# Sparse mixture: the gating at the head of VectorE's step, weight copies ahead of the silu, and rows and outputs one step further apart

## The chip, the core and the metric

One core of a Trainium2 chip runs the whole kernel. The metric is the device time of one execution in microseconds (us), the median of the runs shown. A profile of one more execution tells what each engine did; its times count from the first instruction of the program.

## What is computed

Four layers run one after the other on x, which has 128 sequences of 64 rows of 128 values (8192 rows). Each layer is a layer norm, a block, and a residual that is added with a gate: an attention of 16 heads onto a context, a mixture of 6 experts, an attention of one head, and a mixture of 8 experts of which each row takes two. The change lies in the last layer, and the reference of that one is this:

```python
logits = jnp.einsum('bsd,de->bse', x, Wg)
top_vals, top_idx = jax.lax.top_k(logits, 2)
probs = jax.nn.softmax(top_vals, axis=-1)
weights = jnp.einsum('bsk,bske->bse', probs, onehot)
for e in range(8):                      # Wg: 128 x 8
    u = jnp.einsum('bsd,dh->bsh', x, W1[e])     # 128 x 256
    v = jnp.einsum('bsd,dh->bsh', x, W2[e])     # 128 x 256
    h = u * jax.nn.sigmoid(u) * v
    y = jnp.einsum('bsh,hd->bsd', h, W3[e])     # 256 x 128
    out = out + y * weights[..., e][..., None]
x = x + jnp.tanh(g_ffn[1]) * out
```

All of it is in float32.

## The kernel before

The first layer runs by itself, up to about 280 us. Layers two, three and the routing of layer four then run over 16 groups of 512 rows as one pipeline written out by hand (`STEPS`). Each engine has its own program; semaphores tie them together, and each engine works strictly in the order that its program has.

The last layer is sparse: every row is sent twice, once for each expert that it chose. GpSimd scatters the normalized rows with indirect DMAs into a table in memory, sorted by expert (`scatter`, line 1115, 8 DMAs of 128 rows for each group). The two halves of the rows have plans of their own, 71 tiles of 128 sorted rows each, 142 tiles in all (`DTILES`). Each engine has a function `sparse(t)`, called for t = 0, 1, 2, ...; one call is one step of that engine. What a step does for which tile is set by `HIDDEN` (2) and `OUT` (4):

- TensorE (`sparse`, from line 1848): the hidden products of tile t - HIDDEN (line 1860: four products of 128 x 128 x 128, each shown as two matmuls, so 8 in the trace), the transpose of tile t's rows (line 1870), the output product of tile t - OUT (line 1879: 4 matmuls in the trace). The last of them raises `ends_mm`.
- ScalarE (from line 1621): the silu of tile t - HIDDEN (line 1629), then the copy of the w1 and w2 of tile t's expert (line 1636) into one of three buffers, `w12`. Tile t's copy overwrites the weights of tile t - 3 and waits for that tile's hidden products.
- VectorE (from line 1365): waits for `ends_mm` of step t, copies tile t's transposed rows out of PSUM (`xT`, line 1372) and the two columns behind each row (line 1373, which frees the row's buffer), gates tile t - HIDDEN (line 1377: silu times the other half of the hidden products, `h_ready`), weighs tile t - OUT with its share (line 1388, `share_ready`), and copies the w3 of tile t's expert (line 1394). From step 108 to step 139 each step also adds a piece of the finished half to X (line 1409).
- GpSimd: `keep_share(t, step)` waits for tile t's share and for TensorE's step `step`, and then scatters the 128 results with an indirect DMA into `contributions` (line 1131). For tiles from 6 on that step is t + OUT + 1 plus a head start that falls from 10 to 0.
- SyncE loads tile t's sorted rows into one of seven buffers as soon as VectorE frees it, and later reads `contributions` back in pairs.

The transposes of tiles 0 to 16 use one PSUM bank, so the transpose of tile t waits there for the copy of tile t - 1; from tile 17 on two banks take turns, and it waits for the copy of tile t - 2 (lines 1864 to 1870). The hidden products alternate between two banks: those of tile m wait for the gating of tile m - 2. The output products do too, and wait for the share of tile w - 2.

The first 16 steps are interleaved by hand with what is left of the routing of groups 13, 14 and 15 (lines 1478 to 1505 on VectorE, 1661 to 1690 on ScalarE, 1905 to 1931 on TensorE). There VectorE's `route1(14)` lies behind its step 3, and `inverse_sums(15)`, the end of the attention of the last group, behind its step 5. After that group's statistics GpSimd makes its deviation and goes on with the scatters of groups 14 and 15 and with the shares (lines 1144 to 1154).

Of the kernel before, what the change touches and what calls it, by code (L numbers as in the profile page):

```python
# [5 lines left out]
ALU = mybir.AluOpType  # L6
ACT = mybir.ActivationFunctionType
# [6 lines left out]
P = 128  # L14
# [19 lines left out]
DTILES = HALVES * HALF_TILES  # L34
# [882 lines left out]
def mixtures_and_attention(nc, sb, psum, sem, c, a, X, dispatch, out):  # L917
# [67 lines left out]
    STEPS = range(G + 3)  # L985

    KH = HID1 // P
    HIDDEN, OUT = 2, 4
    KEEP = 32
    ROWS = 7  # L990
    rows = [sb(f"d_rows{i}", [P, ROW], F32) for i in range(ROWS)]
# [4 lines left out]
    silu = tails[0:2]  # L996
    d_hidden = [b.rearrange("p (k n) -> p k n", k=KH) for b in tails[2:6]]
# [7 lines left out]
    uv, y_bank = bank[0:2], (bank[5], bank[2])  # L1005

    def tr_bank(t):
        return bank[4] if t > 16 and t % 2 else bank[3]
# [3 lines left out]
    hidden_mm, ends_mm, silu_done, h_ready, share_ready = (sem(f"d_{n}") for n in ("hidden_mm", "ends_mm", "silu_done", "h_ready", "share"))  # L1012
# [15 lines left out]
    def store_group(eng, g):  # L1028
        group_added(eng, g)
        eng.dma_start(out.rearrange("(t p) d -> p t d", p=P)[:, bass.ts(g, GT), :], X[:, bass.ts(g, GT), :]).then_inc(stored, 16)  # L1030
# [6 lines left out]
    with nc.Block() as block:  # L1037
# [120 lines left out]
        def _(dve):  # L1158
# [206 lines left out]
            def sparse(t):  # L1365


                dve.wait_ge(ends_mm, t + 1)
                if t < DTILES:
                    if t >= 4:  # L1370
                        dve.wait_ge(hidden_mm, t - 3)
                    dve.tensor_copy(xT[t % 4][:], tr_bank(t)[:, 0:P]).then_inc(d_xT_ready, 1)  # L1372
                    dve.tensor_copy(ends[:, t % KEEP, :], rows[t % ROWS][:, D:ROW]).then_inc(row_read, 1)
                m = t - HIDDEN
                if 0 <= m < DTILES:
                    dve.wait_ge(silu_done, m + 1)
                    dve.tensor_tensor(d_hidden[m % 4].rearrange("p k n -> p (k n)"), silu[m % 2],
                                      uv[m % 2][:, KH * P:2 * KH * P], ALU.mult).then_inc(h_ready, 1)
                w = t - OUT
                if w >= 0:  # L1380
                    dve.wait_ge(row_read, w + 1)
                    if w % 4 == 0:
                        here = slice(w % KEEP, w % KEEP + min(4, DTILES - w))
                        if w >= KEEP:
                            dve.wait_ge(kept[w // 4 % 8], 64 * (w // KEEP))
                        dve.wait_ge(row_read, min(w + 4, DTILES))
                        dve.tensor_copy(token[:, here], ends[:, here, 0])
                    dve.tensor_scalar(shares[w % KEEP], y_bank[w % 2][:, 0:D], ends[:, w % KEEP, 1:2], None,  # L1388
                                      ALU.mult).then_inc(share_ready, 1)
                if t < DTILES:  # L1390
                    if t % 4 == 0:
                        dve.wait_ge(dispatch.planned, 1 if t + 4 <= HALF_TILES else 2)
                        experts[:] = dispatch.four_tiles(mybir.EngineType.DVE, dispatch.tile_expert, t, E1 - 1)
                    dve.tensor_copy(w3[t % 8], c.w3[:, bass.ds(experts[t % 4], 1)].rearrange("p a b d -> p (a b d)")).then_inc(w3_ready, 1)
                g, q = (t - ADDS_AT) // 4, (t - ADDS_AT) % 4
                if 0 <= g < GH:
                    add_piece(g, q // 2, q % 2)
# [5 lines left out]
            def add_piece(g, k, half):  # L1403

                two = slice(g * GT + 2 * half, g * GT + 2 * half + 2)
                dve.wait_ge(pair_loaded[g % 4], 16 * (g // 4) + 16)
                if k == 1:
                    dve.wait_ge(added, 4 * g + half + 1)
                dve.tensor_tensor(X[:, two, :], X[:, two, :], both[g % 4][:, 2 * half:2 * half + 2, k], ALU.add).then_inc(added, 1)
# [104 lines left out]
        def _(act):  # L1514
# [106 lines left out]
            def sparse(t):  # L1621


                m = t - HIDDEN
                if m >= 0:
                    act.wait_ge(hidden_mm, m + 1)
                    if m >= 2:
                        act.wait_ge(h_ready, m - 1)
                    act.activation(silu[m % 2], uv[m % 2][:, 0:KH * P], ACT.Silu).then_inc(silu_done, 1)  # L1629
                if t < DTILES:  # L1630
                    if t % 4 == 0:
                        act.wait_ge(dispatch.planned, 1 if t + 4 <= HALF_TILES else 2)
                        experts[:] = dispatch.four_tiles(mybir.EngineType.Activation, dispatch.tile_expert, t, E1 - 1)
                    if t >= 3:
                        act.wait_ge(hidden_mm, t - 2)
                    act.copy(w12[t % 3][:], c.w12[:, bass.ds(experts[t % 4], 1)].rearrange("d a i h -> d (a i h)")).then_inc(w12_ready, 1)  # L1636
                g = (t - ADDS_AT - 6) // 4
                if (t - ADDS_AT) % 4 == 2 and 0 <= g < GH:
                    store_group(act, g)
# [375 lines left out]
```

## Time and profile before

| what | value |
|---|---|
| median of 3 runs | 832.14 us (831.29 to 833.84) |
| the profiled execution | 830.79 us, of which the span from the first to the last instruction is 829.0 us |
| busy, share of the span | TensorE 91%, VectorE 83%, ScalarE 69%, GpSimd 57% |
| mean granted TensorE clock | 0.965 |
| sparse steps on TensorE | 578.0 to 800.2 us |

The profile has one row for a group of instructions or for a single one; PE is TensorE, PEld its weight loads, DVE VectorE, ACT ScalarE, POOL GpSimd, SP SyncE, and an engine's name with a q behind it its sequencer. L1131 is line 1131 of the kernel. A row of the timeline gives the start, the duration, the engine, the line, what is written and read, the count, and in brackets how long the engine was idle before it and what ended that.

### The profile page before, as it was taken

To read this page: it belongs to the slowest core of one execution; us is meant where nothing else is said; L and a number is where in the kernel's file an instruction comes from. 1 tells how busy PE (TensorE), PEld (TensorE's weight loads), DVE (VectorE), ACT (ScalarE), POOL (GpSimd) and SP (SyncE) were. 2 spreads that over 40 slices of the span, in tenths; PEclk is the share of its full clock that TensorE was granted. 3 is DMA by queue.
4 is the path that set the end of the run, shared out by engine and by line. 5 is a ranking of instruction groups with operands and counts; after the bars stand their busy time and mean duration, and the time that the engine had idled before them with its cause. 6 is when DMAs were issued, how large, how long until landed. Compare 5 with 4: busy or idle time off the path is not lost. (4 is left out here: it accounts for less than half of the span.)

```text
span 829.0 us, 26458 instructions
## 1 busy us (share of the span) xinstructions
PE 757.5 (91%) x8408; PEld 586.2 (71%) x8408; DVE 687.8 (83%) x2993; ACT 571.0 (69%) x1209; POOL 474.0 (57%) x504
## 2 busy tenths in 40 slices
PE   3999999999999997999999999998799999999950
PEld 2566666666666664667767767766799999999950
DVE  3889898898989896888888889977689888889955
ACT  2777777777777764688898888855566666666630
POOL 3445544444555501225777777786577777777770
PEclk9999999999999996999999999989899999999985
DMA  9100001000000003001111111123233443346728
GB/s 248 56 25 26 23 23 43 22 22 22 22 22 22 2 3 65 1 11 36 46 44 57 46 43 56 47 63 84 56 93 96 112 112 98 100 141 203 218 82 304
DMA packets 62213, 57.96 MB, mean 70 GB/s; under 512 B 10321, under 2 KB 52100, under 8 KB 62116
## 3 DMA queue, kind: packets, MB, share of 16 engines
q1 hardware_dynamic: 44547, 34.25, 15.7%
q0 software_dynamic: 8640, 17.84, 6.3%
q10 hardware_dynamic: 8928, 4.70, 2.0%
q8 instruction: 45, 0.74, 0.4%
q14 instruction: 53, 0.43, 0.2%
HBM read 32.74 MB, written 24.02 MB: 68 GB/s over the span
## 5 line engine op out<-in xcount | busy, mean ns | idle before, releaser
L1131 POOL DMA_INDIRECT contributions<-v_heads,d_token x142 | 143.9, 1013 | 43.4 <-issue 20.7
L1860 PE MATMUL bc_bank<-d_xT,d_w 128*128 128x128 f32 x1136 | 152.4, 278 | 0.1
L1115 POOL DMA_INDIRECT sorted_rows<-r_send,r_slots x128 | 126.3, 987 | 44.7 <-issue 39.8
L1860 PEld LDWEIGHTS bc_bank<-d_xT,d_w 128*128 128x128 f32 x1136 | 140.0, 194 | 0.6 <-issue 0.4
L1629 ACT ACTIVATE b_hidden<-bc_bank 128x256 f32<-128x256 f32 x142 | 54.6, 384 | 78.4 <-PE bc_bank L1860 76.7
L494 POOL TENSOR_SCALAR a_k_heads<-a_kT,first 128x512 f32<-128x512 f32 x60 | 93.1, 1570 | 0.8 <-ACT a_kT L547 0.8
L1636 ACT COPY d_w<-w 128x512 f32 x142 | 87.0, 613 | 2.5 <-issue 0.4
L571 ACT ACTIVATE a_probs<-a_scores 128x1024 f32<-128x1024 f32 x64 | 65.6, 1025 | 29.2 <-PE a_scores L673 29.1
L412 DVE TENSOR_REDUCE a_neg_max<-a_scores 128x16 f32<-128x1024 f32 x64 | 78.1, 1221 | 8.6 <-PE a_scores L663 7.0
L578 ACT COPY a_probsT<-a_probsT_bank 128x512 f32<-128x512 f32 x128 | 74.8, 584 | 14.4 <-PE a_probsT_bank L690 13.9
L690 PE MATMUL a_probsT_bank<-first,a_probs 128*128 128x128 f32 x512 | 80.6, 280 | 2.2 <-ACT a_probsT L578 0.3
L409 DVE TENSOR_REDUCE a_denom<-a_probs 128x16 f32<-128x1024 f32 x64 | 77.4, 1209 | 1.7 <-issue 1.3
L663 PE MATMUL a_scores<-a_k_heads,a_qT 32*64 32x256 f32 x1024 | 70.8, 391 | 2.8 <-issue 2.7
L485 POOL TENSOR_TENSOR X<-X,out_bias 128x512 f32 (+1 forms) x16 | 20.3, 1270 | 87.8 <-ACT a_xn L534 85.1
L690 PEld LDWEIGHTS a_probsT_bank<-first,a_probs 128*128 128x128 f32 x512 | 58.3, 143 | 12.5 <-issue 6.0
L1372 DVE COPY d_xT<-bc_bank 128x128 f32<-128x128 f32 x142 | 41.2, 290 | 27.4 <-PE bc_bank L1879 25.0
L1705 PE MATMUL bc_bank<-b_xnT,w 128*128 128x512 f32 x96 | 50.4, 637 | 0.1
L1388 DVE TENSOR_SCALAR v_heads<-bc_bank,d_ends 128x128 f32<-128x128 f32 x142 | 48.9, 345 | 0.5 <-PE bc_bank L1879 0.5
L1756 PE MATMUL bc_bank<-w,b_weighted 128*128 128x128 f32 x384 | 46.8, 278 | 0.0
L663 PEld LDWEIGHTS a_scores<-a_k_heads,a_qT 32*64 32x64 f32 x1024 | 33.1, 132 | 19.4 <-issue 9.5
L1879 PE MATMUL bc_bank<-w_in,b_hidden 128*128 128x128 f32 x288 | 45.0, 280 | 0.5 <-DVE v_heads L1388 0.5
L1756 PEld LDWEIGHTS bc_bank<-w,b_weighted 128*128 128x128 f32 x384 | 44.1, 192 | 0.4
(212 smaller groups left out, 1860.4 us busy)
## 6 DMA issues: line engine op xcount, KB each, us to landing
d_rows<-sorted_rows SPq DMA_DIRECT2D x142, 65.0 KB
X<-in_x SPq DMA_DIRECT2D x16, 256.0 KB, 3.1
b_hidden<-contributions SPq DMA_DIRECT2D x8, 512.0 KB
b_weighted<-contributions SPq DMA_DIRECT2D x8, 512.0 KB
out_x<-X ACTq DMA_DIRECT2D x16, 256.0 KB
ctxT<-in_ctx_T SPq DMA_DIRECT2D x16, 192.0 KB, 3.0
c_ctxT<-in_ctx_T SPq DMA_DIRECT2D x16, 192.0 KB
contributions<-v_heads,d_token POOLq DMA_INDIRECT x142
```

The lines of the kernel that those rows point to most:

```text
L409: dve.reduce_sum(denom[:], probs[u % 2][:].rearrange("p (h k) -> p h k", k=S), AX_X).then_inc(sum_done, 1)
L412: dve.tensor_reduce(neg_max[:], scores[u % 2][:].rearrange("p a (h k) -> p (a h) k", k=S), AX_X, ALU.max, negate=True).then_inc(max_done, 1)
L494: last = pool.tensor_scalar(keys_of_head(par, j), kT[:], c.head_of_group[:, j:j + 1], None, ALU.mult)
L571: act.activation(probs[(u + 1) % 2][:], scores[(u + 1) % 2][:].rearrange("p a n -> p (a n)"), ACT.Exp, scale=SCALE0).then_inc(exp_done, 1)
L578: act.copy(probsT[u % 2][:, half * HU // 2:(half + 1) * HU // 2, :].rearrange("p u q -> p (u q)"), probsT_bank[:]).then_inc(pT_ev, 1)
L663: last = pe.matmul(scores[u % 2][S * b:S * b + S, s, bass.ts(h, 4 * S)], qT[par][rows_in, h, tile, :], k_heads[par][rows_in, tile, h].rear ...
L690: last = pe.transpose(probsT_bank[:, bass.ts(k, P)], probs[u % 2][:, bass.ts(half * HU // 2 + k, P)], c.ident[:])
L1115: pool.indirect_dma_start(dispatch.rows, bass.IndirectOffsetOnAxis(ap=slots[n % 2][:, k, j:j + 1], axis=0), send[n % 2][k][:, j, :], None) ...
L1131: pool.indirect_dma_start(dispatch.contributions, bass.IndirectOffsetOnAxis(ap=token[:, t % KEEP:t % KEEP + 1], axis=0), shares[t % KEEP], ...
L1636: act.copy(w12[t % 3][:], c.w12[:, bass.ds(experts[t % 4], 1)].rearrange("d a i h -> d (a i h)")).then_inc(w12_ready, 1)
L1756: last = pe.matmul(y[:, bass.ts(j, P)], weighted[n % 2][:, k, bass.ts(j, P)], c.w2_0[:, k, :], start=(k == 0), stop=(k == C0 - 1))
L1860: last = pe.matmul(uv[m % 2][:, bass.ts(i, P)], w12[m % 3][:, bass.ts(i, P)], xT[m % 4][:], start=True, stop=True)
```

## The change

`HIDDEN` becomes 3 and `OUT` 5: hidden products, silu and gating come three steps behind the transpose instead of two, and outputs and shares five instead of four. In VectorE's step the gating moves ahead of the `xT` copy. In ScalarE's step the copy of the weights moves ahead of the silu. There is one step more in all.

```diff
-    HIDDEN, OUT = 2, 4
+    HIDDEN, OUT = 3, 5
...
                 dve.wait_ge(ends_mm, t + 1)
+                m = t - HIDDEN
+                if 0 <= m < DTILES:
+                    dve.wait_ge(silu_done, m + 1)
+                    dve.tensor_tensor(d_hidden[m % 4].rearrange("p k n -> p (k n)"), silu[m % 2],
+                                      uv[m % 2][:, KH * P:2 * KH * P], ALU.mult).then_inc(h_ready, 1)
                 if t < DTILES:
                     if t >= 4:
                         dve.wait_ge(hidden_mm, t - 3)
                     dve.tensor_copy(xT[t % 4][:], tr_bank(t)[:, 0:P]).then_inc(d_xT_ready, 1)
                     dve.tensor_copy(ends[:, t % KEEP, :], rows[t % ROWS][:, D:ROW]).then_inc(row_read, 1)
-                m = t - HIDDEN
-                if 0 <= m < DTILES:
-                    dve.wait_ge(silu_done, m + 1)
-                    dve.tensor_tensor(d_hidden[m % 4].rearrange("p k n -> p (k n)"), silu[m % 2],
-                                      uv[m % 2][:, KH * P:2 * KH * P], ALU.mult).then_inc(h_ready, 1)
...
             def sparse(t):
-                m = t - HIDDEN
-                if m >= 0:
-                    act.wait_ge(hidden_mm, m + 1)
-                    if m >= 2:
-                        act.wait_ge(h_ready, m - 1)
-                    act.activation(silu[m % 2], uv[m % 2][:, 0:KH * P], ACT.Silu).then_inc(silu_done, 1)
                 if t < DTILES:
...
                     if t >= 3:
                         act.wait_ge(hidden_mm, t - 2)
                     act.copy(w12[t % 3][:], c.w12[:, bass.ds(experts[t % 4], 1)].rearrange("d a i h -> d (a i h)")).then_inc(w12_ready, 1)
+                m = t - HIDDEN
+                if m >= 0:
+                    act.wait_ge(hidden_mm, m + 1)
+                    if m >= 2:
+                        act.wait_ge(h_ready, m - 1)
+                    act.activation(silu[m % 2], uv[m % 2][:, 0:KH * P], ACT.Silu).then_inc(silu_done, 1)
```

## Rows read from the trace of the kernel before

**Rows 1.** The page: busy time by engine; the scatter of the shares among the groups.

```profile
PE 757.5 (91%) x8408; PEld 586.2 (71%) x8408; DVE 687.8 (83%) x2993; ACT 571.0 (69%) x1209; POOL 474.0 (57%) x504
...
L1131 POOL DMA_INDIRECT contributions<-v_heads,d_token x142 | 143.9, 1013 | 43.4 <-issue 20.7
```

**Rows 2.** Windows: stretch, length, busy (count) of PE, PEld, DVE, ACT, POOL, clock, DMA.

```profile
640.00:660.00 20.00, 20.00 (x181) 20.00 (x181) 16.40 (x73) 12.72 (x28) 15.12 (x17) 1.00 0.42 109
...
760.00:780.00 20.00, 20.00 (x182) 20.00 (x181) 20.00 (x88) 12.70 (x29) 15.69 (x15) 1.00 0.76 219
```

**Rows 3.** The chain of waits: start, length, what.

```profile
805.84 2.22 DMA contributions<-v_heads,d_token
```

**Rows 4.** The timeline of GpSimd, its indirect DMAs.

```profile
597.38 1.06 POOL L1115 DMA_INDIRECT sorted_rows<-r_send,r_slots  x1 [0.53 <-PE bc_bank L1879]
600.64 0.96 POOL L1115 DMA_INDIRECT sorted_rows<-r_send,r_slots  x1 [2.20 <-PE bc_bank L1879]
...
788.46 1.15 POOL L1131 DMA_INDIRECT contributions<-v_heads,d_token  x1 [0.30 <-DVE v_heads L1388]
...
802.05 0.96 POOL L1131 DMA_INDIRECT contributions<-v_heads,d_token  x1 [0.30 <-issue]
...
805.84 0.95 POOL L1131 DMA_INDIRECT contributions<-v_heads,d_token  x1 [0.31 <-issue]
```

**Rows 5.** The timeline at the end: outputs of step 143, share of tile 141.

```profile
798.01 0.61 PE L1879 MATMUL bc_bank<-w_in,b_weighted 128*128 128x128 f32 x4
...
800.25 0.35 DVE L1388 TENSOR_SCALAR v_heads<-bc_bank,d_ends 128x128 f32<-128x128 f32 x1 [0.54 <-PE bc_bank L1879]
```

**Rows 6.** The timeline of one late step, 787.2 to 789.6.

```profile
787.28 0.29 DVE L1372 COPY d_xT<-bc_bank 128x128 f32<-128x128 f32 x1
...
787.56 0.42 DVE L1377 TENSOR_TENSOR b_hidden<-b_hidden,bc_bank 128x256 f32<-128x256 f32 x1
...
787.89 0.35 DVE L1388 TENSOR_SCALAR v_heads<-bc_bank,d_ends 128x128 f32<-128x128 f32 x1
787.98 0.27 PE L1870 MATMUL bc_bank<-first,d_rows 128*128 128x128 f32 x1
...
788.17 0.39 ACT L1629 ACTIVATE b_hidden<-bc_bank 128x256 f32<-128x256 f32 x1 [0.56 <-PE bc_bank L1860]
788.35 0.42 DVE L1409 TENSOR_TENSOR X<-X,b_weighted 128x256 f32<-128x256 f32 x1
...
788.53 1.06 PE L1860 MATMUL bc_bank<-d_xT,d_w 128*128 128x128 f32 x8
788.62 0.62 ACT L1636 COPY d_w<-w 128x512 f32 x1
788.73 0.29 DVE L1372 COPY d_xT<-bc_bank 128x128 f32<-128x128 f32 x1
```

**Rows 7.** The timeline of the first sparse steps, by engine.

```profile
582.04 1.28 ACT L1629 ACT_TABLE_LOAD   x1
...
584.13 0.59 ACT L1586 COPY r_xrT<-bc_pair 128x512 f32<-128x512 f32 x1
...
582.57 1.06 PE L1860 MATMUL bc_bank<-d_xT,d_w 128*128 128x128 f32 x8
...
584.77 1.06 PE L1820 MATMUL bc_bank<-w_route,r_xrT 128*128 128x8 f32 x8 [1.03 <-ACT r_xrT L1586]
...
596.29 0.30 PE L1870 MATMUL bc_bank<-first,d_rows 128*128 128x128 f32 x1 [1.94 <-DVE d_xT L1372]
...
585.93 0.39 DVE L793 MAX8 r_sorted<-bc_bank 128x8 f32<-128x8 f32 x4 [0.27 <-PE bc_bank L1820]
...
587.46 0.19 DVE L1331 TENSOR_TENSOR r_chosen<-r_picks 128x32 bf16<-128x32 f32 x1
...
592.00 0.18 DVE L1163 RECIPROCAL c_rec<-bc_pair 128x4 f32<-128x4 f32 x1
```

**Rows 8.** Windows over the first sparse steps, columns as in rows 2.

```profile
588.00:590.00 2.00, 2.00 (x12) 2.00 (x11) 1.22 (x6) 0.73 (x2) 1.47 (x2) 0.53 0.22 43
```

## The prediction

> **What bounds the kernel now.** I read the page first. TensorE is the busiest engine, GpSimd among the least [rows 1]. The windows make that sharper: from 640 us on TensorE has no idle time at all, 182 matmuls in 20 us at full clock [rows 2]. A step has 13 of them (8 hidden, 1 transpose, 4 output), so it lasts 13 x 20 / 182 = 1.43 us at least; the starts of two hidden groups or two `xT` copies lie 1.45 us apart [rows 6]. So one would say that TensorE sets the end and that only work taken from it counts.
>
> The chain of waits, read next, says otherwise: from its end it goes back through the last additions and the reading of `contributions` to the landing of GpSimd's last indirect DMA, issued at 805.84 [rows 3]. TensorE and VectorE were done with tile 141 at 800.60 [rows 5]. GpSimd's own timeline shows why. From 600.64 to 805.84 it issues 157 indirect DMAs (7 of group 14, 6 shares, 8 of group 15, 136 shares), and before each one but the first of these it was idle for 0.30 to 0.32 us, never longer [rows 4]: that is its own step from one to the next (43.4 us over 142 is 0.31 [rows 1]). It never waits for a share. The DMA at 802.05 is that of tile 138, the fourth from the end; what it must wait for, TensorE's step 143, ended at 798.62 [rows 5]. So GpSimd is 3.43 us late there, and I found no tile with less from tile 6 on.
>
> The sparse stage is therefore a queue on GpSimd: it begins at 600.64, lasts 205.20 + 0.95 = 206.15 us, and 22.2 us of reading back and adding follow, up to 829.0. TensorE runs beside it with **3.4 us of slack**. That is little: both are near the bound, and a change can lose time on either.
>
> **The change, part by part.**
>
> *Steady steps.* Nothing is added on GpSimd or TensorE. ScalarE copies the weights first (0.62), so the silu (0.39) ends about 1.0 us after the hidden products instead of 0.4; TensorE's transpose and outputs take 5 x 0.11 = 0.56 of that, and VectorE, which now has the silu at the head of its queue, starts each step some 0.4 us later. Behind its wait lie the `xT` copy, the freeing of the row buffer, the share and the w3 copy, all shifted alike. VectorE's step takes 788.73 - 787.28 = 1.45 us with the added piece [rows 6]; it is busy for all of 760 to 780, but for 16.40 of 20 before [rows 2]. A constant shift costs it nothing so long as its step fits in 1.45, and the parts are the same. For TensorE, the gating of tile m ends about 1.4 us after its hidden products against 1.3 now, and the bank is wanted again 2.0 after. In these steps the cover is 0.6 us, so I cost them at 0; without it every step would pay. The row loads go out some 0.7 us later, with seven steps (10 us) of buffers: 0. GpSimd's DMAs take 1.15 instead of 0.96 where VectorE adds pieces [rows 4]; the number of those copies and additions doesn't change: 0.
>
> *Where GpSimd's queue begins.* It begins after the statistics of group 15, which follow `inverse_sums(15)` at 592.00. Two things move ahead of that. The silu of tile 0 and its table load (0.39 + 1.28) no longer lie before the copy of the routed rows at 584.13 [rows 7]: up to 1.67 us gained. But VectorE's step 3 now holds the gating of tile 0, whose hidden products run in TensorE's step 3, ending near 583.63; then come the weight copy, the table load and the silu: 583.63 + 0.62 + 1.28 + 0.39 = 585.92. After the gating (0.33), `xT` (0.29) and the w3 copy (some 0.2 of the 0.46 from the share to the added piece [rows 6]) `route1(14)` starts at 586.7, 0.8 us later than its 585.93. It takes 1.72 (587.46 + 0.19 - 585.93 [rows 7]), to 588.5; step 4's gating and `xT` end at 589.1. TensorE's transpose and the first output (0.56) bring it to 589.8 with the hand-overs, and the attention's 8 matmuls to some 590.9. Beside them runs VectorE's step 5 (1.45 - 0.42 = 1.0), its gating some 0.4 late behind a silu: to 591.3. So `inverse_sums(15)` comes at 591.3 instead of 592.00: -0.7. The other end: TensorE has only transposes until 582 and may be at the lower clock in step 3. At 0.53 of the clock it did 12 matmuls in 2 us [rows 8] where it does 18 at full clock [rows 2]; 8 hidden matmuls would take 0.45 more, and those of tiles 1 and 2 would each add to it in part, say 1.2 in all: +0.5. I take **-0.3**, nearer to the gain, as only the first hidden group is on the path for certain.
>
> The clock of 0.53 at 588 to 590, nearly all at the 1.2 GHz level [rows 8], came after TensorE had stood for 1.03 us ahead of 584.77 and done products of only 8 columns [rows 7]. The Trainium skill, "TensorE: Matmul & The Clock Gate", Part 1, says that the throttled clock is the default and that activity releases it. By that rule the emptier steps 0 to 2 cost clock; with the row's timing alone the start moves by -0.7, with the rule by +0.5.
>
> The idle 2.20 us before 600.64 [rows 4] has no cause that I can name: the step that this scatter waits for had ended. I leave it as it is (0); it could go (-2.2), or grow by as much.
>
> *TensorE's slack.* At step 7 TensorE waits for VectorE (1.94 us [rows 7]) and after that hardly ever. At that point it will have done one hidden group and one output less than now: 12 x 0.11 = 1.3 us more are left. On top comes the single transpose bank up to tile 16. The transpose of tile t + 1 waits for the copy of tile t, which now sits behind the gating of tile t - 3. The round: silu queue 0.03, weight copy 0.62, silu 0.39, gating to `xT` 0.33, `xT` 0.29, three hand-overs of about 0.03, and 1.61 from a transpose to the end of the next hidden group (788.53 + 1.06 - 787.98) [rows 6]. That is 3.36 us for two steps instead of 2.90, so 0.23 a step for the nine steps from 8 to 16: 2.1. TensorE ends 3.4 us later, within 0.1 of GpSimd's slack of 3.43. Bounds: 1.3 if routing work hides the waits, which leaves GpSimd's end alone; 1.3 + 9 x 0.43 = 5.2 if every step pays in full, 1.8 more than the slack. I take **+0.3**, as the ends lie on one side.
>
> *Sum.* -0.3 + 0 + 0.3 = 0.0 us on the profiled 830.79. The median of the runs is 1.35 above that execution; I set the forecast against the median: **832.1 us**.
>
> **Rivals.**
>
> *A, the forecast: GpSimd's queue stays the bound.* For it: 157 DMAs without a wait. Against it: slack and loss are nearly equal. Its own range is -1.5 to +1.8, so 830.6 to 833.9. Chance 0.70.
>
> *B, slower: TensorE loses more than GpSimd's slack* in steps 3 to 16, by VectorE's wait for the silu ahead of the `xT` copy. It decides from a loss of 3.4 us on; from there each us adds one to the end. If all 14 steps pay 0.43 (6.0), the pipeline's 1.3 comes on top, and one more stretch at the lower clock like that of 588 to 590 (6 matmuls, 0.7 us, for each 2 us; say twice that), the loss is 8.7, and the end 5.3 later: 837.4. For it: TensorE waits for `xT` already at 596.29 [rows 7], and VectorE is the engine that is never idle late [rows 2]. Against: routing work stands between many of these steps and hides waits. Chance 0.15.
> By the Trainium skill's rule on the clock (the same page and part) B is likelier than these rows alone make it, since every wait of TensorE invites the lower level.
>
> *C, faster: the queue begins earlier.* The idle 2.20 goes and the start gains 0.7: -2.9. TensorE then becomes the bound, at -3.43 plus its loss; with the 1.3 alone that is -2.1, so 830.0; only if the prologue also gives TensorE time does it come near -2.9. Chance 0.15, nearly half of it beyond 0.3%.
>
> That the change doesn't do what it says is part of A: "gating first" doesn't gate earlier, since the silu itself is later, behind the weight copy.
>
> **How the numbers follow.** What a measurement of this kernel can tell from no change is about 0.3%, 2.5 us. All of A is within it, and 0.08 of C; B is beyond it. Same 0.78, faster 0.07, slower 0.15. The range leaves out about 0.1 on each side: 829.3 cuts the outer half of C, 836.0 most of B's upper part.
>
> **What would show it.** Right: GpSimd's timeline without idle time over 0.3 from about 600.3 to its last DMA near 806.5, TensorE's last matmul near 803.6 (800.2 now), VectorE's `xT` copies at 16 and before with TensorE waiting for them, and a smaller lag of GpSimd behind TensorE at the end. Wrong towards B: GpSimd's DMAs released by TensorE or VectorE with gaps over 0.3 after 620. Wrong towards C: the first unbroken scatter before 598.5. The steady step is refuted if TensorE shows under 182 matmuls in 20 us between 640 and 740. The whole is wrong if the last indirect DMA moves and the time doesn't, or the reverse.

## The result and the profile after

The changed kernel takes 836.01 us (median), the kernel before, run beside it, 831.01: a ratio of 1.0062 [1.0047, 1.0077], slower by 5.0 us. That is outside the forecast's bound of 0.3%, on the side of rival B, and 0.01 us above the range.

The profiled execution took 839.37 us with a span of 837.6, which is 8.6 more than before's 829.0. Three stretches make that up. The first sparse transpose starts 5.2 us later (583.24 against 578.01), the sparse stage from there to the end of GpSimd's last indirect DMA takes 3.55 us longer (232.33 against 228.78), and reading back and adding takes 0.2 less. The first part is no work of the change: TensorE ran at the 1.2 GHz level from 567 to 591, after it had stood for 3.17 us ahead of 568.21, which is before any changed instruction. A second profile of the changed kernel (below) starts only 0.95 us late and shows the same 3.55 for the stage. So the stage is what has to be explained.

The page of the changed kernel, busy time by engine and the scatter of the shares:

```profile
PE 763.8 (91%) x8408; PEld 588.8 (70%) x8408; DVE 689.6 (82%) x2993; ACT 568.1 (68%) x1209; POOL 469.5 (56%) x504
...
L1131 POOL DMA_INDIRECT contributions<-v_heads,d_token x142 | 139.2, 980 | 50.7 <-issue 35.9
```

GpSimd is now less busy than in [rows 1] and idle for 7.3 us more ahead of the same 142 DMAs: it waits, where before it only queued.

Windows of the changed kernel (columns as in [rows 2]):

```profile
640.00:660.00 20.00, 20.00 (x182) 20.00 (x181) 16.61 (x77) 12.33 (x29) 15.43 (x16) 1.00 0.36 98
660.00:680.00 20.00, 19.96 (x180) 19.80 (x179) 16.26 (x73) 12.45 (x28) 15.12 (x17) 1.00 0.49 124
...
720.00:740.00 20.00, 19.94 (x179) 19.78 (x178) 16.26 (x72) 12.14 (x28) 15.11 (x17) 1.00 0.36 98
...
760.00:780.00 20.00, 20.00 (x177) 19.85 (x176) 20.00 (x84) 11.84 (x27) 12.60 (x14) 1.00 0.76 217
...
567.00:591.00 24.00, 19.60 (x90) 16.02 (x90) 9.09 (x52) 12.17 (x27) 14.62 (x19) 0.51 0.24 62
591.00:607.00 16.00, 11.76 (x97) 10.90 (x97) 11.33 (x66) 9.06 (x20) 5.91 (x9) 0.99 0.19 44
```

Between 640 and 660 the step is as long as before. From 660 to 680 and from 720 to 740 it is not: 180 and 179 matmuls, where before has 182 in each; the prediction had named fewer than 182 between 640 and 740 as the sign against its steady step. Between 760 and 780, where VectorE adds pieces, TensorE does 177 matmuls instead of the 182 of [rows 2], at full clock.

The chain of waits still goes back to GpSimd's last DMA, as in [rows 3]:

```profile
814.61 2.21 DMA contributions<-v_heads,d_token
```

GpSimd's timeline shows what is new. The 2.20 us ahead of the second scatter of group 14 are there as in [rows 4]; the unbroken queue is not:

```profile
606.54 0.96 POOL L1115 DMA_INDIRECT sorted_rows<-r_send,r_slots  x1 [2.20 <-issue]
...
779.83 0.96 POOL L1131 DMA_INDIRECT contributions<-v_heads,d_token  x1 [0.51 <-issue]
781.42 0.96 POOL L1131 DMA_INDIRECT contributions<-v_heads,d_token  x1 [0.63 <-issue]
785.00 0.96 POOL L1131 DMA_INDIRECT contributions<-v_heads,d_token  x1 [2.62 <-PE bc_bank L1879]
786.26 0.95 POOL L1131 DMA_INDIRECT contributions<-v_heads,d_token  x1 [0.31 <-issue]
...
814.61 0.95 POOL L1131 DMA_INDIRECT contributions<-v_heads,d_token  x1 [0.30 <-issue]
```

Gaps of 0.51 and 0.63 mean that GpSimd has caught up and waits for each share. Then it stands for 2.62 us at 785.00, the DMA of tile 119, and from there on it queues again to the end. VectorE's shares beside it:

```profile
780.27 0.34 DVE L1388 TENSOR_SCALAR v_heads<-bc_bank,d_ends 128x128 f32<-128x128 f32 x1
781.73 0.34 DVE L1388 TENSOR_SCALAR v_heads<-bc_bank,d_ends 128x128 f32<-128x128 f32 x1
...
811.05 0.35 DVE L1388 TENSOR_SCALAR v_heads<-bc_bank,d_ends 128x128 f32<-128x128 f32 x1 [0.54 <-PE bc_bank L1879]
```

The share of tile 118 ends at 780.61 and its DMA starts 0.82 us behind it (781.42). The share of tile 119 ends at 782.07, and its DMA starts 2.93 us behind it, though its input has long been there. I call this distance **GpSimd's lag**. The last share ends at 811.40, so the last DMA lags 3.21; before it was 5.24 (805.84 less 800.60, [rows 5]). The wait named in brackets (a TensorE step) had ended too.

The first sparse steps, by engine:

```profile
568.21 1.11 PE L1798 MATMUL bc_pair<-first,r_send 128*128 128x128 f32 x4 [3.17 <-ACT r_send L275]
...
583.24 0.48 PE L1870 MATMUL bc_bank<-first,d_rows 128*128 128x128 f32 x1
...
588.27 1.92 PE L1860 MATMUL bc_bank<-d_xT,d_w 128*128 128x128 f32 x8
...
602.53 0.30 PE L1870 MATMUL bc_bank<-first,d_rows 128*128 128x128 f32 x1 [2.35 <-DVE d_xT L1377]
...
597.91 0.18 DVE L1163 RECIPROCAL c_rec<-bc_pair 128x4 f32<-128x4 f32 x1
...
601.76 0.42 DVE L1372 TENSOR_TENSOR b_weighted<-b_hidden,bc_bank 128x256 f32<-128x256 f32 x1
602.10 0.28 DVE L1377 COPY d_xT<-bc_bank 128x128 f32<-128x128 f32 x1
...
605.36 0.42 DVE L1372 TENSOR_TENSOR b_hidden<-b_hidden,bc_bank 128x256 f32<-128x256 f32 x1 [0.83 <-ACT b_hidden L1636]
```

`inverse_sums(15)` comes 14.67 us behind the first transpose (597.91 less 583.24), before 13.99 (592.00 [rows 7] less 578.01). VectorE waits for the silu at the head of its step (0.83), and TensorE waits for the `xT` copy behind it (2.35), as in [rows 7] with 1.94.

### The profile page after: what moved, and what is told of

Its sections match the earlier page's. It is cut to its first block and busy times, and to the rows that moved or that the text cites. A ratio compares the mean times of both kernels' runs of the same rounds, so it can differ in the third digit from the quotient of the medians.

```text
span 837.6 us, 26460 instructions
## 1 busy us (share of the span) xinstructions
PE 763.8 (91%) x8408; PEld 588.8 (70%) x8408; DVE 689.6 (82%) x2993; ACT 568.1 (68%) x1209; POOL 469.5 (56%) x504
## 5 line engine op out<-in xcount | busy, mean ns | idle before, releaser
L1131 POOL DMA_INDIRECT contributions<-v_heads,d_token x142 | 139.2, 980 | 50.7 <-issue 35.9
L1372 DVE TENSOR_TENSOR b_hidden<-b_hidden,bc_bank 128x256 f32<-128x256 f32 x72 | 30.1, 418 | 20.6 <-ACT b_hidden L1636 15.2
L1870 PE MATMUL bc_bank<-first,d_rows 128*128 128x128 f32 x142 | 39.7, 280 | 6.8 <-DVE d_xT L1377 6.5
L1394 DVE COPY w_in<-w 128x256 f32 x142 | 45.2, 319 | 0.1
```

The lines of the kernel that those rows point to most:

```text
L1131: pool.indirect_dma_start(dispatch.contributions, bass.IndirectOffsetOnAxis(ap=token[:, t % KEEP:t % KEEP + 1], axis=0), shares[t % KEEP], ...
```

## The experiments

All stage numbers of this table count from the first sparse transpose of the same profile, read off the timelines: the starts of the transposes, the end of the last output, GpSimd's DMAs, and the lag as above. "Steps from 8" is TensorE's time from the ninth transpose to its last output. Ratios are to the kernel before, run beside it.

| kernel | ratio, 95% | steps 8 to 16 | steps from 8 | queue starts | last DMA ends | lag, tile 118 | lag, tile 119 | lag, last tile |
|---|---|---|---|---|---|---|---|---|
| before | 1 | 14.35 | 201.36 | 22.63 | 228.78 | 4.63 | 4.59 | 5.24 |
| after | 1.0062 [1.0047, 1.0077] | 16.43 | 206.87 | 23.30 | 232.33 | 0.82 | 2.93 | 3.21 |
| after_again | 1.0068 [1.0045, 1.0090] | 16.44 | 206.98 | 23.20 | 232.33 | 0.82 | 2.93 | 3.21 |
| depth_only | 1.0020 [1.0005, 1.0035] | 14.36 | 202.87 | 24.27 | 230.26 | 3.12 | 3.33 | 3.98 |
| orders_only | 0.9987 [0.9966, 1.0008] | 14.88 | 201.84 | 23.27 | 226.95 | 3.06 | 3.15 | 2.89 |
| orders_again | 1.0004 [0.9980, 1.0027] | 14.94 | 201.88 | 21.47 | 227.48 | 2.06 | 3.33 | 3.97 |
| depth_gate_first | 1.0023 [1.0005, 1.0042] | 15.27 | 203.56 | 23.37 | 229.82 | 1.67 | 3.33 | 3.97 |
| depth_copy_first | 1.0026 [1.0008, 1.0044] | 14.61 | 203.37 | 22.54 | 228.60 | 1.67 | 3.14 | 4.16 |
| old_order_to_16 | 1.0038 [1.0014, 1.0062] | 14.60 | 203.73 | 23.54 | 231.54 | 0.82 | 2.93 | 4.46 |
| te_late_2 | 0.9999 [0.9983, 1.0014] | 14.33 | 203.31 | 24.12 | 230.95 | 1.68 | 3.33 | 3.98 |
| te_late_5 | 1.0033 [1.0015, 1.0050] | 14.45 | 206.08 | 21.16 | 230.59 | 1.68 | 3.33 | 3.98 |
| pool_nops | 1.0004 [0.9985, 1.0023] | 14.32 | 201.34 | 21.42 | 227.79 | 6.03 | 6.02 | 6.49 |
| before_pool_late | 1.0106 [1.0078, 1.0134] | 14.26 | 201.76 | 26.48 | 232.24 | 8.92 | 8.99 | 9.02 |
| after_pool_late | 1.0058 [1.0037, 1.0080] | 16.37 | 205.73 | 29.99 | 234.42 | 3.11 | 3.19 | 4.47 |
| early_shares | 0.9990 [0.9967, 1.0014] | 14.32 | 201.64 | | 229.97 | 1.22 | 3.34 | 3.98 |

The part ahead of the ninth transpose differs by some microseconds between profiles, whatever the kernel (it took 20.84 us in before and 18.62 in pool_nops, which doesn't touch TensorE), so columns from step 8 on and the lags tell more than the absolute ends.

### Is the slack real? More work on TensorE in the kernel before

Step 20's hidden products are done three times (te_late_2) or six times (te_late_5): 1.8 or 4.5 us more, with nothing else changed.

```diff
-                    for i in range(2 * KH):
-                        last = pe.matmul(uv[m % 2][:, bass.ts(i, P)], w12[m % 3][:, bass.ts(i, P)], xT[m % 4][:], start=True, stop=True)
+                    for i in range(2 * KH * (6 if t == 20 else 1)):
+                        last = pe.matmul(uv[m % 2][:, bass.ts(i % (2 * KH), P)], w12[m % 3][:, bass.ts(i % (2 * KH), P)], xT[m % 4][:], start=True, stop=True)
```

> The kernel before with one delay: in step 20 TensorE does its hidden products three times (the same values), 16 matmuls or 1.8 us more. It measures the slack of TensorE behind GpSimd's queue. Theory P (the slack is 3.4 us, as the prediction had it): nothing changes, GpSimd without gaps, ratio 1.000. Theory C (GpSimd's sequencer stands still for 2.6 us at the share of tile 118 or so, and the lag of GpSimd is what hides it; the true slack is some 0.7 us): a gap of 1 to 2 us opens there and the last indirect DMA comes 0.5 to 1.5 us later relative to the first transpose, ratio 1.001 to 1.002.

> The same with the hidden products of step 20 six times, 40 matmuls or 4.5 us more. Theory P: 4.5 - 3.4 = 1.1 us later, ratio 1.0013. Theory C: GpSimd is released by the shares from the middle of the stage on, its whole stall of 2.6 us shows near tile 118, and the last indirect DMA comes 3 to 4 us later, ratio 1.004 to 1.005.

Measured: 1.8 us cost nothing that can be told (0.9999), 4.5 us cost 0.33% [0.15, 0.50], that is 2.7 us (1.2 to 4.2). GpSimd's timeline of te_late_5 about tile 119:

```profile
773.87 1.13 POOL L1131 DMA_INDIRECT contributions<-v_heads,d_token  x1 [0.30 <-DVE v_heads L1388]
775.32 1.13 POOL L1131 DMA_INDIRECT contributions<-v_heads,d_token  x1 [0.32 <-DVE v_heads L1388]
778.42 0.96 POOL L1131 DMA_INDIRECT contributions<-v_heads,d_token  x1 [1.97 <-DVE v_heads L1388]
```

The gap of the changed kernel is here without the change, at the same tile. And the last lag is 3.98 in both, as in depth_only and early_shares: no run with VectorE's step as it was brings GpSimd nearer than that to the last share. The kernel before has 5.24, so its true slack is 5.24 - 3.98 = **1.26 us**. (With the gating first the last lag is no fixed number: orders_only and orders_again, the same kernel, have 2.89 and 3.97.) By that slack, 4.5 us cost 3.2 and 1.8 cost 0.5, both inside the intervals; by the 3.43 of the prediction they would cost 1.1 and 0, and 1.1 is just below the interval of te_late_5. Counted from the ninth transpose, the last DMA ends 3.47 us later than in before in te_late_5 (its first eight steps took 19.18, before's 20.84: 230.59 - 19.18 against 228.78 - 20.84) and 0.69 later in te_late_2 (22.32).

### What stands at tile 119

GpSimd's sequencer stands for 2.61 us ahead of the DMA of tile 119 in the kernel before too, where GpSimd's DMAs show nothing of it, as the queue is 4.6 us deep there: the share of tile 119 (770.50) ends at 770.84, its DMA starts at 775.43 with the usual gap. The sequencer, which runs ahead of the engine, does show it. Of the waits of GpSimd's program (line 65), 771.3 to 774.0 holds two, one at either end (771.34 and 773.97):

```profile
L65 POOLq EVENT_SEMAPHORE  x2: 17/17/17, 771.3 to 774.0; - x2
...
774.03 1.10 POOL L1131 DMA_INDIRECT contributions<-v_heads,d_token  x1 [0.30 <-DVE v_heads L1388]
775.43 1.12 POOL L1131 DMA_INDIRECT contributions<-v_heads,d_token  x1 [0.31 <-DVE v_heads L1388]
...
770.50 0.34 DVE L1388 TENSOR_SCALAR v_heads<-bc_bank,d_ends 128x128 f32<-128x128 f32 x1
```

This DMA is the 248th indirect one of the program, and the second scatter of group 14, with its 2.20 us, the 114th. Two edits asked whether such a stop goes with the place in the program, or with the count. pool_nops puts 48 empty instructions ahead of group 14's statistics, where GpSimd has time; the extra DMAs repeat the eight scatters of group 4 at step 11, so that each later DMA has a number higher by eight.

```diff
+            for _ in range(48):
+                pool.nop(nofuse=True)
             spread_deviation(ln2, 14)
```

```diff
+                if i == 11:
+                    wait_alone(pool, dispatch.sent[0], 16 * 2 * GT * 3)
+                    for j in range(2 * GT):
+                        pool.indirect_dma_start(dispatch.rows, bass.IndirectOffsetOnAxis(ap=slots[0][:, j // GT, j % GT:j % GT + 1], axis=0),
+                                                send[0][j // GT][:, j % GT, :], None).then_inc(dispatch.sent[0], 16)
                 spread_deviation(ln2, i - 5)
```

> The kernel before with 48 instructions that do nothing in GpSimd's program ahead of the deviation of group 14. It asks where the two stalls of GpSimd's sequencer come from (2.2 us before the second scatter of group 14, 2.6 us at tile 118). If they belong to places in its program (code), they come earlier by 48 instructions: some 8 to 15 indirect DMAs. If they belong to the number of the indirect DMA (the ring of descriptors), they stay at the same DMAs. The first one, moved ahead of the wait for group 15, would be hidden, and the queue begin 2 us earlier.

> The kernel before, with the eight scatters of group 4 done a second time at step 11 of the attention stage (same rows, same places), so that every later indirect DMA has a number higher by eight. GpSimd's stalls were of 2.2 us ahead of the 114th and of 2.6 us at the 248th indirect DMA. Theory (the stall belongs to the count of indirect DMAs): the same two numbers stall, which are now the second scatter of group 13 and the share of tile 111, eight DMAs earlier in the program; the stretch ahead of the second scatter of group 14 loses its 2.2 us, so the unbroken queue can begin up to 2.2 us earlier after the first sparse transpose than the mean of +22.3 us, if GpSimd is not needed during group 13; the time falls by 0 to 2.2 us, as TensorE's slack allows. Rival (the stall belongs to the place in the program or to what runs beside it): both stalls stay at the second scatter of group 14 and the share of tile 119, and the time stays, or rises if the eight DMAs (8 times 1.26 us) delay the attention stage.

> The same eight repeated scatters in the changed kernel. Theory (count): the stalls sit at the second scatter of group 13 and at the share of tile 111; the bound there is the shares, not the queue's start, so the time stays within 1 us of the changed kernel's 1.006 times the kernel before, unless the earlier stall at tile 111 leaves GpSimd time to catch up. Rival (place): the stall of 2.6 us stays at the share of tile 119 and the time stays at 1.006.

pool_nops moved neither stop. Nor does either go with the loading of code: no packets of the kind "instruction" moved between 782.2 and 784.7 in the changed kernel (tile 119) or between 597.1 and 600.3 in extra_dmas_before (the first stop), though in before some did during the first.

The eight DMAs delay the attention stage (the first sparse transpose starts 17.3 us later in extra_dmas_before, and the ratios are 1.0169 [1.0143, 1.0196] and 1.0302 [1.0273, 1.0331]), so their times say nothing on the end. GpSimd's timeline of extra_dmas_before does: second scatter of group 13, first two of group 14, tile 119.

```profile
600.53 0.97 POOL L1115 DMA_INDIRECT sorted_rows<-r_send,r_slots  x1 [2.20 <-issue]
...
616.64 1.06 POOL L1115 DMA_INDIRECT sorted_rows<-r_send,r_slots  x1 [0.51 <-PE bc_bank L1884]
618.00 0.96 POOL L1115 DMA_INDIRECT sorted_rows<-r_send,r_slots  x1 [0.30 <-issue]
...
793.62 0.96 POOL L1131 DMA_INDIRECT contributions<-v_heads,d_token  x1 [1.97 <-DVE v_heads L1393]
```

The 2.20 us moved eight DMAs up: they are still ahead of the 114th, now group 13's, so that stop goes with the count. With it gone, the second scatter of group 14 starts 22.65 us after the first transpose, as in before (22.63). But the first eight steps took 1.85 us more in this profile (22.69 against 20.84) and the first scatter of the group came 1.92 later; counted from the ninth transpose, the queue starts at -0.04, where before, te_late_2, te_late_5 and pool_nops have 1.79 to 2.81. So the stop did hold the queue up. Of what its going gave, 1.25 us could be used: GpSimd came to tile 119 only 1.68 us behind tile 118's share, stood there, and its last lag is 3.99 instead of 5.24.

The second stop did not move: it stays at tile 119, now the 256th, against the theory. In extra_dmas_after it is there too (2.64 at tile 119). What it belongs to stays open; that it is there in every profile, and that it takes 2.61 us of GpSimd's sequencer, is shown.

### Which part of the change loses TensorE's time

The depth alone; the two orders alone, twice; the depth with either order; and the whole change with the old order of VectorE's step up to tile 16.

```diff
-    HIDDEN, OUT = 2, 4
+    HIDDEN, OUT = 3, 5
```

> HIDDEN 3 and OUT 5 alone; the orders on VectorE and ScalarE as before. Theory S (TensorE loses its slack of 3.4 us in the first sixteen steps, where one transpose bank puts the xT copy behind the gating and the silu): only the pipeline's 1.3 us is lost, TensorE stays under the slack, GpSimd issues without gaps over 0.3 us, and the time is that of before within 0.3%. Rival L (the shares come late in every step): VectorE's step is not later than before, so no change either. Rival D (the deeper pipeline costs by itself, by its later outputs): 3 to 5 us slower, 1.004 to 1.006.

```diff
 (the change, without the depth)
-    HIDDEN, OUT = 3, 5
+    HIDDEN, OUT = 2, 4
```

> Both new orders (gating first, weight copy ahead of the silu) with HIDDEN 2 and OUT 4. There the copy of tile t waits for the hidden products of tile t - 3, done a step before, so it no longer stands between the hidden products and their silu. Theory S (it takes all three parts together: the depth puts the copy behind the same hidden products as the silu): steps 8 to 16 take 14.4 to 15.3 us as with the gating first alone (16.4 in the whole change), no other step is longer, ratio 1.000 to 1.002. Rival G (the two orders alone cost): 16 us or more there and 1.004 or more.

> Both orders of the change without the deeper pipeline, a second time, with more runs. First time the ratio was 0.9987 [0.9966, 1.0008]. Theory (what it loses on TensorE in steps 8 to 16 is 0.5 us, within the true slack of some 0.7, and the queue's length is shorter by fewer collisions): between 0.997 and 1.000. Rival (the orders cost nothing and give nothing; the first look was spread): 1.000 within 0.001.

The depth with the gating first (VectorE's part of the change), and the depth with the weights first (ScalarE's part):

> HIDDEN 3 and OUT 5 with the gating first on VectorE, but the silu ahead of the weight copy on ScalarE as before. Theory S: the silu ends 0.4 us after the hidden products, before ends_mm; the round by way of the xT copy is 2.75 us for two steps, under the 2.90 that TensorE needs, so nothing beyond 1.3 to 2 us is lost and the time is that of before within 0.3%. Rival G (the gating ahead of the xT copy is what costs, wherever the silu stands): 3 to 5 us slower, as the whole change.

> HIDDEN 3 and OUT 5 with the weight copy ahead of the silu on ScalarE, but the xT copy ahead of the gating on VectorE as before. Theory S: the xT copy no longer waits for the silu, so TensorE loses 1.3 us only, and the time is that of before within 0.3%. Rival L (the silu is 0.6 us later in every step, and with it gating, share and GpSimd's start): GpSimd shows gaps over 0.3 us late in the stage, and the time is 3 to 5 us over before.

```diff
 (the change; gate() is the gating at the head of VectorE's step)
-                gate()
+                if t > 16:
+                    gate()
                 if t < DTILES:
...
                     dve.tensor_copy(ends[:, t % KEEP, :], rows[t % ROWS][:, D:ROW]).then_inc(row_read, 1)
+                if t <= 16:
+                    gate()
```

> The whole change, but on VectorE the gating stays behind the xT copy in steps 0 to 16 and moves ahead of it only from step 17 on. Theory S: the cost arises in the first sixteen steps alone; TensorE loses 1.3 us, GpSimd keeps a lag of 2 us or more, and the time is that of before within 0.3%. Rival L (late shares in the steady steps): 3 to 5 us slower, as the whole change, with gaps over 0.3 us on GpSimd after 700 us.

> The changed kernel a second time, for another profile. The first transpose came 5.2 us later in its first profile than before the change, with TensorE at the lower clock from 567 to 591. If that belongs to the execution, this profile begins its sparse steps within 2 us of 578, and the stage from there to the last indirect DMA is again 3 to 4 us longer than the 227.8 of before. If it belongs to the change, the sparse steps begin near 583 again.

The table has the answer. From step 8 on the depth costs TensorE 1.51 us, the orders alone 0.48 and 0.52, both together 5.51 and 5.62 (206.87 and 206.98 less 201.36). Neither part alone loses much in steps 8 to 16 (14.36 and 14.9 against 14.35), and the depth with one order 0.9 or 0.3; all three lose 2.08. Going back to the old order up to tile 16 takes 1.83 of that away, and 1.3 us of the later steps with it, and the ratio falls to 1.0038; the lag of 2 us or more and the time within 0.3% that were expected of it did not come (0.82 at tile 118). The orders alone make no difference that can be measured: the first 0.9987 was spread, the second says 1.0004.

### Whether GpSimd or the shares set the end

The scatters of group 14 wait for TensorE's step 9, so that the queue starts later; and, the other way, two shares go ahead of group 15's statistics.

```diff
-            scatter_paced(14, (6, 6, 7, 8, 8, 9, 10, 10))
+            scatter_paced(14, (9, 9, 9, 9, 9, 9, 10, 10))
```

```diff
+            for t in range(2):
+                keep_share(t, t + OUT)
             spread_deviation(ln2, 15)
...
-            for t, step in enumerate((11, 12, 12, 13, 14, 14)):
+            for t, step in ((2, 12), (3, 13), (4, 14), (5, 14)):
```

> The kernel before with GpSimd's queue begun later: the scatters of group 14 wait for TensorE's step 9 instead of 6, some 4.3 us. If GpSimd's queue is the bound, as the prediction had it, the last indirect DMA comes later by all of it: ratio 1.005. If TensorE or the shares were the bound, nothing changes.

> The same edit in the changed kernel. Theory C (there GpSimd waits for shares and shows a stall of its own, 7.4 us of idle in all, and gets 4.4 us back as it collides less with VectorE): a queue that begins 3.9 us later finds the shares ready, shows little of the stall, and ends only about 1 us later than in the changed kernel, ratio to before 1.007 to 1.008. If GpSimd's own queue were still the bound: 3.9 us later, ratio 1.011.

> A version meant to be faster than before: GpSimd scatters the shares of tiles 0 and 1 while it waits for group 15 anyway, ahead of that group's deviation. Theory C: two DMAs (2.5 us) leave the queue, and the stall ahead of the 114th indirect DMA (2.2 us) falls into idle time, so the queue could end 4.7 us earlier; but then GpSimd has no lag left, waits for shares and shows its second stall, which gives back some 3.3 us: 1 to 2 us faster, ratio 0.998 to 0.999. If the lag were worth its full 3.4 us: ratio 0.996.

In the kernel before, a queue that starts 3.85 us later ends 3.46 later (26.48 to 22.63, 232.24 to 228.78): GpSimd is the bound there, as the prediction had it. Its other runs were longer than the profiled one (833.68, then 838.40 to 841.76), so that the ratio is 1.0106 where 1.005 was expected; what they add has no trace and stays open. In the changed kernel a start 6.7 us later moves the end by 2.1 only (29.99 to 23.30, 234.42 to 232.33; about 1 was expected), and the time by nothing that can be told (1.0058): the shares and tile 119 are the bound there. early_shares took 0.9990 [0.9967, 1.0014]. With two shares less in the queue GpSimd came to tile 119 with a lag of 1.22 behind tile 118, stood for 2.61 and ended with a lag of 3.98, where it had started with two DMAs less to do. Of the 3.41 us gained ahead of tile 119 (4.63 to 1.22), 1.26 are left at the end (5.24 to 3.98); the rest is lost at that tile.

after_pool_late shows one more thing. Groups by line, VectorE's w3 copy and GpSimd's scatters of shares: 764 to 784 of the kernel before,

```profile
L1394 DVE COPY w_in<-w 128x256 f32 x14 | 4.0, 284 | 0.0
...
L1131 POOL DMA_INDIRECT contributions<-v_heads,d_token x14 | 16.0, 1140 | 4.3 <-DVE v_heads L1388 4.0 <-issue 0.3
```

768 to 780 of the changed kernel,

```profile
L1394 DVE COPY w_in<-w 128x256 f32 x8 | 3.4, 421 | 0.0
...
L1131 POOL DMA_INDIRECT contributions<-v_heads,d_token x9 | 8.6, 957 | 5.0 <-issue 5.0
```

and 768 to 780 of after_pool_late:

```profile
L1394 DVE COPY w_in<-w 128x256 f32 x8 | 2.3, 285 | 0.0
...
L1131 POOL DMA_INDIRECT contributions<-v_heads,d_token x10 | 10.0, 1001 | 3.0 <-issue 1.8 <-DVE v_heads L1388 1.2
```

When GpSimd lags by 3 us or more, the copy takes 0.28 us, and in before it is GpSimd's DMA that is long. When GpSimd follows each share at 0.82 us, the w3 copy behind the next share begins some 0.6 us after the DMA; the DMA is short (957 ns) and the copy takes 421. Such a pair in the changed kernel, GpSimd's row first,

```profile
773.72 0.96 POOL L1131 DMA_INDIRECT contributions<-v_heads,d_token  x1 [0.60 <-issue]
...
774.33 0.45 DVE L1394 COPY w_in<-w 128x256 f32 x1
```

and one in after_pool_late:

```profile
774.05 0.96 POOL L1131 DMA_INDIRECT contributions<-v_heads,d_token  x1 [0.30 <-issue]
...
774.56 0.28 DVE L1394 COPY w_in<-w 128x256 f32 x1
```

What counts is at which moment of the DMA the copy begins. In seven profiles (before, after, after_again, after_pool_late, te_late_2, depth_only, orders_only), beside DMAs of 0.96 us, the 193 copies that begin 0.15 to 0.53 us behind the DMA's start take 0.27 to 0.29; the 93 that begin 0.57 to 0.69 behind it take 0.36 to 0.48, and all of them end 1.04 to 1.06 behind it. VectorE's step has no room for that (1.45 us, [rows 6]), and TensorE loses it: the transposes of tiles 120 to 128 take 12.22 us in the changed kernel and 11.59, the undisturbed pace, in after_pool_late; those of 104 to 136 together 1.1 us more than at that pace against 0.1.

## Why the prediction was wrong

- **The start of the queue: a miss of 1 us in sign, with little weight.** Predicted -0.3 between -0.7 and +0.5; measured +0.67 in one profile of the changed kernel and +0.57 in the other (23.30 and 23.20 to 22.63), which goes with `inverse_sums(15)` at +0.68. Kernels with the prologue of before start their queue at 21.16 to 24.12, so the size is no more than the spread. It lies near +0.5, the end that the prediction had reckoned with the clock's price; it took -0.3 as only the first hidden group was sure to be on the path, and that group alone cost more than reckoned (next point). The 2.20 us stayed, as taken.
- **The clock: it was lost in step 3, where the prediction feared it.** The hidden products of tile 0, behind three sparse steps that hold transposes alone, took 1.92 us in both profiles of the changed kernel (at 588.27, and at 583.90 in after_again) against the 1.06 of tile 1 in before [rows 7]: 0.86 more, where 0.45 was reckoned. In after_again TensorE had stood for 0.96, 0.47 and 1.70 us ahead of the three groups of instructions before them, and the granted clock was 0.70 from 582 to 584 and 0.50, the 1.2 GHz level, from 584 to 586. In the first profile the low stretch had begun at 567, before any changed work, and lasted to 591; from 591 to 607 the clock was 0.99. By the rule of the Trainium skill that I set beside this step ("TensorE: Matmul & The Clock Gate", Part 1), the emptier first steps would cost clock; after_again agrees. But before has low stretches of its own (0.53 from 588 to 590 [rows 8], 0.59 from 596 to 600), so the net price isn't known.
- **TensorE's loss in the first 17 steps: right in size, and partly by luck.** 1.3 predicted for the depth, 1.37 measured (from the transpose of tile 141 to the last output, 6.36 instead of 4.99). 2.1 predicted for steps 8 to 16, 2.08 measured; steps 0 to 8 lost 0.06. The wait is the one predicted: TensorE stands for the `xT` copy ahead of the transposes of tiles 9, 13 and 16 (0.28, 0.60 and 0.30 us), where it did not in before, and old_order_to_16 takes 1.83 of the loss away. The sum behind it is not: it let two steps go from 2.90 to 3.36, 0.23 more in each. With the routing work, two of these steps took 3.59 already in before (a quarter of 14.35) and 4.11 after; 1.20 of the 2.08 lie in two steps, those behind the transposes of tiles 12 and 15, and the step behind that of tile 8 lost nothing.
- **Steady steps at 0: wrong, by 2.06 us.** This is what is left of the loss of 5.57 (227.77 less 222.20). The step said that a constant shift costs VectorE nothing as long as its step fits in 1.45 us, and that the number of copies that collide with GpSimd doesn't change. The number doesn't; which engine pays does. About 1.1 us lie in the tiles 104 to 136 and are the w3 copies above. The rest lies in the transposes of 24 to 32 (0.41), 48 to 56 and 80 to 88 (0.3 each). The 0.41 may be spread: the changed kernel takes 12.79 us there, before 12.38, and early_shares and before_pool_late, whose steps are those of before, 12.70 and 12.74. The 0.3 come in each profile of the changed kernel; their cause is open. The Trainium skill ("SBUF — State Buffer", "SBUF: two separate sides") says that VectorE and GpSimd take their shared pair of ports as an exclusive lock, whoever starts first and for the whole instruction, and names float32 copies within SBUF among VectorE's operations that do. The traces agree that one of the two gets longer: in before the DMA (1140 ns, copy 284), in after the copy (421 ns, DMA 957). They don't agree on the whole instruction: a copy that begins 0.15 to 0.53 us behind a DMA's start is not held up at all.
- **The slack of 3.43: wrong, and with it the sign.** It was the distance from TensorE's step to the DMA that waits for it, read at the end of the queue, and I added that no tile has less. A lag that is the same over a whole stretch looks like slack; but to use it, every instruction of GpSimd's must be able to move up. At tile 119 one cannot: its sequencer stands for 2.6 us, hidden as long as it is 3 us or more behind (no gap in depth_only, with 3.12 at tile 118; 1.97 us of gap in te_late_2, with 1.68). What could be used was 5.24 - 3.21 = 2.03 us in the changed kernel, and 1.26 at VectorE's old step. (Some of the expectations above put it at 0.7.)

The terms add up: a loss of 5.57 less 2.03 of usable slack is 3.54, and the last DMA ends 3.55 later in the stage. (Both terms are read from the same two profiles, so that they add up is no test of them; te_late_5 and after_pool_late are.) Predicted was 3.4 less 3.43. Of the missing 3.5 us, 2.1 are the steady steps and 1.4 the slack. The median is 5.0 us up, 3.9 to 6.4 by the interval. The 3.55 is most of it but just under the interval; the later profile adds 0.95 ahead of the sparse steps, and the rest isn't told apart from the spread of the prologue, so its cause is open.

**The rivals.** B came, by its condition (a loss above the slack) though at a lower threshold than the 3.4 it was given, and with less loss than its 8.7: not every step from 3 to 16 paid, in after_again the one low stretch of the clock in the sparse steps came in place of those of before and not on top, and a third of the loss lies in the late steps, where B had none. Its chance of 0.15 rested on a slack and a loss of equal size, for which one should have given the slower side more. Of the 2.20 us, C could have gained about 1.25, as extra_dmas_before shows: the stop at tile 119 takes the rest.

## What to carry to other kernels

A queue that always runs late hides the stops of the engine behind it: before its lag is called slack, delay the other engine by a known amount and see from which microsecond the end follows (here 1.26, not 3.43). Where two engines are within a few microseconds of each other, taking one up to the other changes which of them wins each collision, so steps that the edit doesn't touch may get longer. And parts of a change that cost nothing or 1.5 us alone may cost 5.5 together, once the slack is used and the rounds close.

## What the runs showed of the hardware

- GpSimd's sequencer stands still, without any wait that the trace shows, for some 2.2 us ahead of the 114th indirect DMA of the program (it moves with the count) and for 2.61 us ahead of the DMA of tile 119 (it doesn't move with eight more DMAs, nor with 48 empty instructions). Both are there in profiles in which no code is loaded meanwhile; the cause of both is open.
- An indirect DMA of 128 rows takes GpSimd 0.96 us and 0.30 to the next; beside VectorE's copies and additions either the DMA (0.96 to 1.14 on average in 764 to 784 of before) or the copy (0.28 to 0.42 in 768 to 780 of after) gets longer. Copies that begin 0.57 to 0.69 us behind the start of a DMA of 0.96 ended 1.04 to 1.06 behind it; those that begin 0.15 to 0.53 behind it took their usual 0.28.
